# GpSimd makes the first chunk of the last layer's weights within the first attention, and VectorE moves every sixth row's words

## The chip, the cores and the metric

The kernel runs on all 8 cores of one Trainium2 chip; each core computes its share of the queries and nothing is exchanged between them. TensorE (PE) multiplies, VectorE (DVE), ScalarE (ACT) and GpSimd (POOL) work beside it, and SyncE (SP) issues most transfers. The metric is the device time in microseconds of the slowest core, as the median of several runs.

## The reference

Two layers, each an attention over a context and a feed-forward part. What matters here, cut from the reference:

```python
# first attention: 16 heads of 16, queries and keys rounded to 8 bits, softmax rounded to 8 bits
attn = jnp.einsum('bhqd,bhkd->bhqk', q, k)
attn = jax.nn.softmax(attn.astype(jnp.float32), axis=-1)
attn = _fq_unsigned(attn, axis=-1)
out = jnp.einsum('bhqk,bhkd->bhqd', attn, v)
...
# weights of the last feed-forward part, in groups of 64
w = w_fp32.astype(jnp.bfloat16)
w_g = w.reshape(-1, g)
scale = jnp.clip(jnp.mean(jnp.abs(w_g), axis=-1, keepdims=True), 1e-08, None)
q = jnp.clip(jnp.round(w_g / scale), -1, 1)
w_hat = (q * scale).reshape(w.shape)
return w + jax.lax.stop_gradient(w_hat - w)
```

A core has 256 of the 2048 queries, so two tiles of 128, and all 2048 keys of the first attention.

## The kernel before

The program is a row of blocks, and in each block every engine has its own list of instructions, in the order in which the loops write them; semaphores join the lists, and a block ends for all engines together. Four stages follow one another: keys and values (to 63.7 us in the profile), the first attention (to 168.8), its projection and the first feed-forward part (to 215.5), and the second layer (to the end).

**The first attention** (`l0_attention`) has 32 rows: 16 heads by two tiles, numbered n = 0 to 31. A row is 128 queries by 2048 keys. TensorE makes its scores in two halves into three slots of PSUM (`score`, L937); VectorE multiplies each half by the key steps and takes the largest (`scale`, L996), and makes the bias of the exponential; ScalarE takes the exponential to 8 bits (`exp`, L1026); TensorE transposes pairs of bytes as words of 16 bits (`turn`, L947); VectorE or ScalarE moves the words out of PSUM (`move_words`, L911 on VectorE, L913 on ScalarE); GpSimd spreads the bytes to bf16 (L1073); TensorE multiplies by the values (`weigh`, L961). In one pass of TensorE's loop stand the scores of row n, the turn of row n - 3 and the weighing of row n - 5. VectorE's pass n moves the words of row n - 4, where that is its to do, ahead of the scores of row n. `by_vec` says whose it is: every third row (`BY_VEC` = 3: rows 2, 5, ... 29) and row 30 are VectorE's, and the rest ScalarE's; row 31 is done apart. Of key steps (`kstep_wide`, 1 MB for a head, that is for two rows) three are held. SP issues those of head h only when VectorE has scaled both rows of head h - 3, and behind each a piece of 0.5 to 0.75 MB of the second layer's weights, until there are no more (`load_fold`). GpSimd's loop over the rows has other work between them: at row 4 a bias, at rows 8, 12 and 16 a conversion of ternary weights, at row 20 a mask, and at row 14 the load of the last layer's weights.

**The groups.** Those weights (`g_w`, six chunks of 128 x 1024) are loaded by two transfers that GpSimd issues (`load_groups`, L610 and L612): 1 MB in 2048 pieces of 512 bytes, and 0.5 MB. Each chunk then goes through VectorE's sums and scales (`group_sums`, L620, waits for both transfers; `group_scales`, L628 to L630), GpSimd's quotients, rounded to 8 bits (`round_quotients`, L638 and L639), ScalarE's Sign (`signs`, L645), GpSimd's three steps (`detour`, L653 to L655), TensorE's transposes (`turn_groups`, L664) and ScalarE's moves. VectorE takes the sums of chunks 0 and 1 between its last rows of the attention and both scales at its end. GpSimd makes chunks 0 to 3 in the feed-forward stage, always the quotients of the next chunk ahead of the three steps of this one; chunks 4 and 5 follow in the second layer. ScalarE's Sign of chunk 2 stands between the first tile's `f_qT` (L1167) and the rounding of the second tile's rows (L1162).

Of the kernel before, what the change touches and what calls it, by code (L numbers as in the profile page):

```python
# [632 lines left out]
def round_quotients(k, pool, n):  # L633

    two = n % 2
    link = chain(pool, k.g_quotient_steps, n)
    pool.wait_ge(k.g_scaled, n + 1)
    link(pool.tensor_tensor(k.g_hat[:, two], k.g_w[:, n], k.g_inv[:, n].unsqueeze(2).to_broadcast([P, NGR, GROUP]), ALU.mult))  # L638
    pool.tensor_scalar(k.g_q8[:, two], k.g_hat[:, two], 1.0, 0.0, ALU.mult, ALU.add).then_inc(k.g_rounded, 1)  # L639


def signs(k, act, n):

    act.wait_ge(k.g_rounded, n + 1)
    act.activation(k.g_hat[:, n % 2], k.g_q8[:, n % 2], ACT.Sign).then_inc(k.g_signed, 1)  # L645


def detour(k, pool, n):

    hat, w = k.g_hat[:, n % 2], k.g_w[:, n]  # L650
    link = chain(pool, k.g_detour_steps, 2 * n)
    pool.wait_ge(k.g_signed, n + 1)
    link(pool.tensor_tensor(hat, hat, k.g_scale[:, n].unsqueeze(2).to_broadcast([P, NGR, GROUP]), ALU.mult))  # L653
    link(pool.tensor_tensor(hat, hat, w, ALU.subtract))  # L654
    pool.tensor_tensor(w, w, hat, ALU.add).then_inc(k.g_made, 1)  # L655
    pool.wait_ge(k.g_made, n + 1)


def turn_groups(k, pe, n, to):

    pe.wait_ge(k.g_made, n + 1)
# [17 lines left out]
def l1_begin(k):  # L679
# [20 lines left out]
    (k.g_loaded, k.g_summed, k.g_scaled, k.g_quotient_steps, k.g_detour_steps, k.g_rounded, k.g_signed, k.g_made, k.g_turned, k.g_moved) = k.sems(  # L700
        "g", "loaded summed scaled quotient_steps detour_steps rounded signed made turned moved")
# [153 lines left out]
BY_VEC = 3  # L855
LOAD_ROW = 14
# [8 lines left out]
def l0_attention(k):  # L865
# [62 lines left out]
    with nc.Block() as block:  # L928
# [56 lines left out]
        def _(vec):  # L985
# [19 lines left out]
            for n in range(N0 + 3):  # L1005
                if n in (N0 + 1, N0 + 2):
                    group_sums(k, vec, n - N0 - 1, n - N0)
# [10 lines left out]
            group_scales(k, vec, 0, 2)  # L1018
# [33 lines left out]
        def _(pool):  # L1052
# [5 lines left out]
            for n in range(N0 - 1):  # L1058
# [3 lines left out]
                if n in (8, 12, 16):  # L1062
                    j = (n - 8) // 4
# [5 lines left out]
                if n == 20:  # L1069
                    prepare.mask(pool)  # L1070
                words_moved(pool, n)
# [13 lines left out]
def l0_project_ffn(k):  # L1085
# [62 lines left out]
    with nc.Block() as block:  # L1148
        @block.scalar
        def _(act):  # L1150
# [36 lines left out]
            signs(k, act, 0)  # L1187
# [127 lines left out]
        def _(pool):  # L1315
            round_quotients(k, pool, 0)
            for n in range(EARLY_GROUPS):
                if n + 1 < EARLY_GROUPS:
                    round_quotients(k, pool, n + 1)
                detour(k, pool, n)  # L1320
# [562 lines left out]
```

## Time and profile before

| what | value |
|---|---|
| median of 3 runs | 273.77 us (273.62 to 275.63) |
| time of the profiled execution | 274.68 us |
| its span on the slowest core, core 2 | 272.9 us (cores: 268.7 to 272.9) |
| busy in the span: PE, DVE, ACT, POOL | 73%, 77%, 61%, 52% |
| mean granted TensorE clock, the two dies | 0.898, 0.906 |

The span runs from the first to the last instruction of a core; the execution's own time is 1.8 us longer. Times inside the trace count from the span's start. An engine's busy share is a mean over stages in which different engines set the pace, so the views below are cut by stage.

### The profile page before, as it was taken

How to read it: one execution, taken by the hardware profiler on the slowest of the kernel's cores; microseconds unless marked ns; L12 is line 12 of the kernel's file. 1: busy time of each engine (PE TensorE's matmuls, PEld its weight loads, DVE VectorE, ACT ScalarE, POOL GpSimd, SP SyncE). 2: the span in 40 equal slices, each digit the busy share in tenths (PEclk: the TensorE clock that was granted, in tenths of full speed). 3: DMA queues.
4: the chain of work that ended last, by engine and by line, in shares of the span. 5: the costliest groups of instructions: out<-in, count | busy, mean ns of one | idle time of the engine just before them, and what ended most of it. 6: DMA issues, size and time to landing. Idle time of an engine off the chain costs nothing. (4 is left out here: it accounts for less than half of the span.)

```text
span 272.9 us, 4690 instructions; the slowest of 8 cores (268.7 to 272.9 us)
## 1 busy us (share of the span) xinstructions
PE 199.7 (73%) x1780; PEld 136.9 (50%) x1801; DVE 208.8 (77%) x409; ACT 167.4 (61%) x201; POOL 141.5 (52%) x96
## 2 busy tenths in 40 slices
PE   0679999344659566956586668874676899899995
PEld 0556865141335344534353456721264789566474
DVE  0489498667998989998989998962986346955885
ACT  1031948726999888888988892766863253546310
POOL 4000000031258594998896576999996393790000
PEclk9999889959977979797977979997777799999999
DMA  4999602952899997799986000400000000000001
GB/s 87 168 220 327 219 1 37 297 147 79 196 313 286 274 247 241 228 292 191 220 277 194 4 0 7 112 0 0 2 0 0 4 0 2 2 0 2 0 0 38
DMA packets 12981, 32.18 MB, mean 118 GB/s; under 512 B 1792, under 2 KB 8000, under 8 KB 10816
## 3 DMA queue, kind: packets, MB, share of 16 engines
q1 hardware_dynamic: 10624, 30.32, 38.8%
q0 software_dynamic: 2336, 1.57, 4.9%
q8 instruction: 14, 0.23, 0.3%
q14 instruction: 7, 0.06, 0.1%
HBM read 33.07 MB, written 0.39 MB: 123 GB/s over the span
## 5 line engine op out<-in xcount | busy, mean ns | idle before, releaser
L1073 POOL TENSOR_SCALAR probsT<-words 128x2048 bf16<-128x2048 uint8 x31 | 58.6, 1898 | 29.2 <-DVE words L911 14.4
L1026 ACT ACTIVATE probs<-scores,exp_bias 128x2048 uint8<-128x2048 f32 x32 | 63.9, 1997 | 5.8 <-DVE exp_bias L1002 5.7
L996 DVE CUSTOM_DVE_ANT_0 scores<-ps_s,kstep_wide,top_scores 128x1024 f32<-128x1024 f32 x32 | 43.0, 1344 | 6.3 <-PE ps_s L937 3.7
L937 PE MATMUL ps_s<-kT,qT 128*128 128x512 bf16 x113 | 40.5, 437 | 5.8 <-DVE top_scores L996 3.4
L996 DVE CUSTOM_DVE_ANT_0 scores<-ps_s,kstep_wide,q_step 128x1024 f32<-128x1024 f32 x32 | 40.9, 1279 | 2.3 <-PE ps_s L937 1.2
L947 PE MATMUL ps_w<-ident,probs 128*128 128x128 bf16 x244 | 22.3, 244 | 26.9 <-ACT probs L1026 19.0
L947 PEld LDWEIGHTS ps_w<-ident,probs 128*128 128x128 bf16 x244 | 18.0, 111 | 40.6 <-ACT probs L1026 23.3
L351 PE MATMUL ps_k<-w_qkv,condT 128*128 128x256 f32 x64 | 18.5, 454 | 9.0 <-DMA condT<-in_condT 9.0
L913 ACT ACTIVATE words<-ps_w 128x1024 uint16<-128x1024 uint16 x20 | 20.3, 1017 | 7.4 <-PE ps_w L947 7.4
L961 PEld LDWEIGHTS ps_o<-v_int,probsT 128*128 128x128 bf16 x512 | 18.3, 100 | 10.9 <-issue 4.5
L351 PEld LDWEIGHTS ps_k<-w_qkv,condT 128*128 128x128 f32 x64 | 14.7, 233 | 12.3 <-issue 9.6
L961 PE MATMUL ps_o<-v_int,probsT 128*128 128x16 bf16 x512 | 18.0, 171 | 1.5 <-ACT kvT L801 1.5
L504 POOL TENSOR_SCALAR vT<-vT 128x2048 bf16<-128x2048 int8 x1 | 2.9, 2873 | 30.1 <-DVE vT L590 30.1
L638 POOL TENSOR_TENSOR g_hat<-g_w,g_inv 128x1024 bf16<-128x1024 bf16 x6 | 12.3, 2044 | 8.9 <-POOLq L1148 6.5
L378 PE MATMUL ps_v<-condT,w_qkv 128*128 128x512 f32 x32 | 15.4, 627 | 0.0
L654 POOL TENSOR_TENSOR g_hat<-g_hat,g_w 128x1024 bf16<-128x1024 bf16 x6 | 13.4, 2233 | 0.5
L655 POOL TENSOR_TENSOR g_w<-g_w,g_hat 128x1024 bf16<-128x1024 bf16 x6 | 13.4, 2230 | 0.5
L937 PEld LDWEIGHTS ps_s<-kT,qT 128*128 128x128 bf16 x128 | 9.6, 104 | 7.7 <-DVE top_scores L996 5.8
L653 POOL TENSOR_TENSOR g_hat<-g_hat,g_scale 128x1024 bf16<-128x1024 bf16 x6 | 12.3, 2054 | 0.1
L152 DVE BATCH_NORM_STATS2 stats_ln<-x 128x6 f32<-128x256 f32 x8 | 3.3, 425 | 10.1 <-DMA x<-in_x 9.9
L501 POOL TENSOR_SCALAR q_rows<-q 128x512 bf16<-128x512 int8 x1 | 0.6, 618 | 18.9 <-DVE q L517 18.9
L1545 DVE TENSOR_TENSOR a_qr<-ps_aq,q_tab 128x512 f32<-128x512 f32 x8 | 5.5, 692 | 5.5 <-PE ps_aq L1672 5.4
(272 smaller groups left out, 459.3 us busy)
## 6 DMA issues: line engine op xcount, KB each, us to landing
kstep_wide<-kstep_rows_dram SPq DMA_DIRECT2D x16, 1024.0 KB, 7.9
condT<-in_condT SPq DMA_DIRECT2D x4, 512.0 KB, 11.8
w_o<-in_W_oH SPq DMA_DIRECT2D x4, 512.0 KB, 9.5
w<-in_L_ffn_w1T SPq DMA_DIRECT2D x1, 1024.0 KB, 16.0
w<-in_L_ffn_w2T SPq DMA_DIRECT2D x1, 1024.0 KB, 16.2
w<-in_L_ffn_w3T SPq DMA_DIRECT2D x1, 1024.0 KB, 17.9
g_w<-in_L_ffn_w_gate_up POOLq DMA_DIRECT2D x1, 1024.0 KB, 24.2
uqT<-in_W_uqT SPq DMA_DIRECT2D x1, 768.0 KB, 8.8
```

Of the source, the lines that this page charges most:

```text
L351: last = pe.matmul(ps_k[:, i, :], condT[:, b, tok], w[:, b, D:2 * D], start=(b == 0), stop=(b == KB - 1))
L378: last = pe.matmul(ps_v[n % 2][:], w[:, b, 2 * D + c * P:2 * D + (c + 1) * P], condT[:, b, j * 512:(j + 1) * 512], start=(b == 0), stop=(b ...
L638: link(pool.tensor_tensor(k.g_hat[:, two], k.g_w[:, n], k.g_inv[:, n].unsqueeze(2).to_broadcast([P, NGR, GROUP]), ALU.mult))
L654: link(pool.tensor_tensor(hat, hat, w, ALU.subtract))
L655: pool.tensor_tensor(w, w, hat, ALU.add).then_inc(k.g_made, 1)
L913: eng.activation(to, source, ACT.Copy).then_inc(words_by_act, 1)
L937: last = pe.matmul(ps_s[m % SLOTS][:, j * 512:(j + 1) * 512], k.qT[:, t, h, :], k.kT[:, h // HEADS, cols], start=True, stop=True)
L947: last = pe.transpose(to, words_of[:, b * P:(b + 1) * P], k.ident16[:])
L961: last = pe.matmul(k.ps_o[:, n * HD0:(n + 1) * HD0], probsT[:, n % BUFS, b, r, :], k.v_int[:, b, r, h * HD0:(h + 1) * HD0], start=(b + r = ...
L996: vec.tensor_tensor_reduce(rows[:, n % NEGS, half], ps_s[m % SLOTS][:], k.kstep[:, h % STEPS, half], k.q_step[:, t, h:h + 1], -3e38 if c = ...
L1026: act.activation(probs[:, n % BUFS, :], rows[:, n % NEGS, :], ACT.Exp, bias=bias[:, n % BUFS:n % BUFS + 1], accum_out=k.expsum[:, n:n + 1] ...
L1073: pool.tensor_scalar(probsT[:, n % BUFS], flat(words[:, n % WORD_BUFS]).bitcast(U8).rearrange("p (b n r) -> p b r n", r=2, n=P), 1.0, 0.0, ...
```

## The change

The first chunk of the groups (chunk 0) is made by GpSimd alone inside the first attention. A new function `first_group` has six steps of one instruction each; they stand ahead of GpSimd's rows 10, 14, 18, 22, 26 and 30. A step that clips between -1 and 1 takes the place of ScalarE's Sign. The load of all six chunks moves from GpSimd's row 14 to its row 2, the three conversions from rows 8, 12, 16 to rows 3, 5, 7, and the mask from row 20 to row 9. VectorE takes sums and scales of chunk 0 at the head of its row 8; its reduction waits there for both transfers. In the feed-forward stage GpSimd begins with chunk 1 and ScalarE has one Sign less. `BY_VEC` becomes 6: VectorE moves the words of rows 5, 11, 17, 23, 29 and 30 and ScalarE 25 rows instead of 20.

```diff
+def first_group(k, pool, step):
+    hat, w = k.g_hat[:, 0], k.g_w[:, 0]
+    if step > 0:
+        pool.wait_ge(k.g_first_steps, step)
+    if step == 0:
+        pool.wait_ge(k.g_scaled, 1)
+        last = pool.tensor_tensor(hat, w, k.g_inv[:, 0].unsqueeze(2).to_broadcast([P, NGR, GROUP]), ALU.mult)
+    elif step == 1:
+        last = pool.tensor_scalar(k.g_q8[:, 0], hat, 1.0, 0.0, ALU.mult, ALU.add)
+    elif step == 2:
+        last = pool.tensor_scalar(hat, k.g_q8[:, 0], 1.0, -1.0, ALU.min, ALU.max)
+    elif step == 3:
+        last = pool.tensor_tensor(hat, hat, k.g_scale[:, 0].unsqueeze(2).to_broadcast([P, NGR, GROUP]), ALU.mult)
+    elif step == 4:
+        last = pool.tensor_tensor(hat, hat, w, ALU.subtract)
+    else:
+        last = pool.tensor_tensor(w, w, hat, ALU.add)
+    last.then_inc(k.g_first_steps, 1)
...
 def turn_groups(k, pe, n, to):
-    pe.wait_ge(k.g_made, n + 1)
+    if n == 0:
+        pe.wait_ge(k.g_first_steps, 6)
+    else:
+        pe.wait_ge(k.g_made, n)
...
-BY_VEC = 3
-LOAD_ROW = 14
+BY_VEC = 6
+LOAD_ROW = 2
+SUM_ROW = 8
+FIRST_STEP_ROW = 10
+STEP_ROWS = 4
...
             for n in range(N0 + 3):
-                if n in (N0 + 1, N0 + 2):
-                    group_sums(k, vec, n - N0 - 1, n - N0)
+                if n == SUM_ROW:
+                    group_sums(k, vec, 0, 1)
+                    group_scales(k, vec, 0, 1)
+                if n == N0 + 1:
+                    group_sums(k, vec, 1, 2)
...
-            group_scales(k, vec, 0, 2)
+            group_scales(k, vec, 1, 2)
...
-                if n in (8, 12, 16):
-                    j = (n - 8) // 4
+                if n in (3, 5, 7):
+                    j = (n - 3) // 2
...
-                if n == 20:
+                if n == 9:
                     prepare.mask(pool)
+                step, rest = divmod(n - FIRST_STEP_ROW, STEP_ROWS)
+                if step >= 0 and rest == 0:
+                    first_group(k, pool, step)
...
-            signs(k, act, 0)
             act.activation(k.unused[:, 0:1], k.ones[:, 0:1], ACT.Sqrt)
...
-            round_quotients(k, pool, 0)
-            for n in range(EARLY_GROUPS):
+            round_quotients(k, pool, 1)
+            for n in range(1, EARLY_GROUPS):
```

GpSimd's list in the first attention, from its row 0 on; `probsT<-words` is a row of the attention, `tern` a conversion, `g_w` the load. Before:

```order
L1073 TENSOR_SCALAR probsT<-words 128x2048 x4
L1068 TENSOR_TENSOR x<-x,bias_p 128x512
L1073 TENSOR_SCALAR probsT<-words 128x2048 x4
L1065 TENSOR_SCALAR tern<-tern 128x2048
L1073 TENSOR_SCALAR probsT<-words 128x2048 x4
L1065 TENSOR_SCALAR tern<-tern 128x2048
L1073 TENSOR_SCALAR probsT<-words 128x2048 x2
L610 DMA g_w<-in_L_ffn_w_gate_up 128x16x256
L612 DMA g_w<-in_L_ffn_w_proj 128x2x1024
```

And now:

```order
L1107 TENSOR_SCALAR probsT<-words 128x2048 x2
L610 DMA g_w<-in_L_ffn_w_gate_up 128x16x256
L612 DMA g_w<-in_L_ffn_w_proj 128x2x1024
L1107 TENSOR_SCALAR probsT<-words 128x2048
L1096 TENSOR_SCALAR tern<-tern 128x2048
L1107 TENSOR_SCALAR probsT<-words 128x2048
L1099 TENSOR_TENSOR x<-x,bias_p 128x512
```

The load stood behind 14 rows and stands behind two. Next, VectorE around the head of its row 8 (the first two lines end row 7; after the four of the groups come the first scores of row 8), with what each waits for, in the changed kernel:

```order
L1024 ISA scores,top_scores<-ps_s,kstep_wide,top_scores,q_step 128x1024 [waits at_scaled,at_exp_done,at_scored]
L1024 ISA top_scores 128x1
L620 TENSOR_REDUCE g_inv<-g_w 128x16 [waits g_loaded]
L628 TENSOR_SCALAR g_scale<-g_inv 128x16 [waits g_summed]
L629 TENSOR_SCALAR g_scale<-g_scale 128x16 [waits start_vec_steps]
L630 RECIPROCAL g_inv<-g_scale 128x16 [waits start_vec_steps]
L1024 ISA scores,top_scores<-ps_s,kstep_wide,q_step 128x1024 [waits steps_loaded1,at_exp_done,at_scored]
L1024 ISA top_scores 128x1
```

Before, these stood at the end of the stage, between the last copies of words and the end of VectorE's list:

```order
L620 TENSOR_REDUCE g_inv<-g_w 128x16
L911 COPY words<-ps_s 128x1024
L1017 CAST probsT<-ps_w 128x1024
L628 TENSOR_SCALAR g_scale<-g_inv 128x32
L629 TENSOR_SCALAR g_scale<-g_scale 128x32
```

Between the rows of scores, which take nothing from memory but key steps, VectorE's list now has a wait for GpSimd's two transfers. Last, GpSimd at the end of the attention and at the start of the next stage. Before, the last 11 rows follow one another:

```order
L773 TENSOR_TENSOR mask<-mask,g_q 128x256
L1073 TENSOR_SCALAR probsT<-words 128x2048 x11
L928 UNCONDITIONAL_BRANCH
L1314 UNCONDITIONAL_BRANCH
L638 TENSOR_TENSOR g_hat<-g_w,g_inv 128x1024
```

And now:

```order
L674 TENSOR_TENSOR g_hat<-g_hat,g_w 128x1024
L1107 TENSOR_SCALAR probsT<-words 128x2048 x4
L676 TENSOR_TENSOR g_w<-g_w,g_hat 128x1024
L1107 TENSOR_SCALAR probsT<-words 128x2048
L956 UNCONDITIONAL_BRANCH
```

The last step of chunk 0 stands between the row before last that GpSimd spreads and the last one (rows 29 and 30).

## Rows read from the trace of the kernel before

**Rows 1.** Busy time by engine (count), clock, DMA share, GB/s: first attention

```profile
63.70:168.80 105.10, 72.01 (x909) 45.46 (x921) 96.32 (x179) 88.74 (x92) 72.36 (x50) 0.87 0.74 198
```

**Rows 2.** Who waited for whom, 66 to 165 us: total, times, longest

```profile
DVE scores L996 <- PE ps_s L937: 3.7, 8, 0.8
...
DVE scores L996 <- DMA kstep_wide<-kstep_rows_dram: 1.1, 1, 1.1
```

**Rows 3.** VectorE in order of time: start, duration, instruction, idle time before

```profile
77.35 1.28 DVE L996 CUSTOM_DVE_ANT_0 scores<-ps_s,kstep_wide,q_step 128x1024 f32<-128x1024 f32 x1
...
80.08 0.68 DVE L911 COPY words<-ps_w 128x1024 uint16<-128x1024 uint16 x1
80.69 1.27 DVE L996 CUSTOM_DVE_ANT_0 scores<-ps_s,kstep_wide,q_step 128x1024 f32<-128x1024 f32 x1
...
87.00 1.28 DVE L996 CUSTOM_DVE_ANT_0 scores<-ps_s,kstep_wide,q_step 128x1024 f32<-128x1024 f32 x1
...
159.32 1.34 DVE L996 CUSTOM_DVE_ANT_0 scores<-ps_s,kstep_wide,top_scores 128x1024 f32<-128x1024 f32 x1
```

**Rows 4.** GpSimd in order of time: row 1, and the load's issue

```profile
76.55 1.90 POOL L1073 TENSOR_SCALAR probsT<-words 128x2048 bf16<-128x2048 uint8 x1 [0.99 <-ACT words L913]
...
116.21 1.39 POOL L610 DMA_DIRECT2D g_w<-in_L_ffn_w_gate_up  x1
```

**Rows 5.** DMA issues: KB each, median us from issue to landing

```profile
g_w<-in_L_ffn_w_gate_up POOLq DMA_DIRECT2D x1, 1024.0 KB, 24.2
...
g_w<-in_L_ffn_w_proj POOLq DMA_DIRECT2D x1, 512.0 KB, 29.7
```

**Rows 6.** The tile g_w on core 6, then on core 3: both transfers' landing

```profile
DMA to landing us min/median/max: 17.9/21.9/26.0
...
DMA to landing us min/median/max: 22.7/26.9/31.2
```

**Rows 7.** Queues (packets, MB, share): 69 to 93, 114 to 150, 124 to 126 us

```profile
q1 hardware_dynamic: 1574, 6.65, 96.6%
...
q0 software_dynamic: 2336, 1.57, 37.4%
...
q0 software_dynamic: 516, 0.26, 131.8%
```

**Rows 8.** SP's issues in order of time

```profile
80.19 0.33 SPq L231 DMA_DIRECT2D kstep_wide<-kstep_rows_dram  x1
80.56 1.44 SPq L754 DMA_DIRECT2D wqr<-in_W_qr_twice  x1
```

**Rows 9.** VectorE's sums and scales at the end of the attention

```profile
160.78 1.21 DVE L620 TENSOR_REDUCE g_inv<-g_w 128x16 f32<-128x1024 bf16 x1
...
166.16 0.49 DVE L628 TENSOR_SCALAR g_scale<-g_inv 128x32 bf16<-128x32 f32 x1
...
167.23 0.63 DVE L815 TENSOR_TENSOR cond_own<-ps_s,k_tabs 128x512 f32<-128x512 f32 x1
```

**Rows 10.** ScalarE: a copy of words and the next exponential

```profile
75.46 1.00 ACT L913 ACTIVATE words<-ps_w 128x1024 uint16<-128x1024 uint16 x1
76.37 2.00 ACT L1026 ACTIVATE probs<-scores,exp_bias 128x2048 uint8<-128x2048 f32 x1
```

**Rows 11.** GpSimd's last rows, one step of a chunk, TensorE's last weighing

```profile
162.67 3.94 POOL L1073 TENSOR_SCALAR probsT<-words 128x2048 bf16<-128x2048 uint8 x2 [0.77 <-DVE words L911]
...
189.06 2.12 POOL L655 TENSOR_TENSOR g_w<-g_w,g_hat 128x1024 bf16<-128x1024 bf16 x1
...
167.41 0.96 PE L961 MATMUL ps_o<-v_int,probsT 128*128 128x16 bf16 x32
```

**Rows 12.** Feed-forward stage: GpSimd, ScalarE and VectorE in order of time

```profile
173.84 1.06 POOL L639 TENSOR_SCALAR g_q<-g_hat 128x1024 int8<-128x1024 bf16 x1
...
184.97 1.06 ACT L645 ACTIVATE g_hat<-g_q 128x1024 bf16<-128x1024 int8 x1 [3.32 <-POOL g_q L639]
...
189.05 1.41 DVE L1273 SCALAR_TENSOR_TENSOR f_h<-ps_fh,f_level,f_sil 128x512 f32<-128x512 f32 x2 [6.75 <-ACT f_sil L1173]
```

More of the change, by code:

```diff
@@ L635, in round_quotients @@
     two = n % 2
-    link = chain(pool, k.g_quotient_steps, n)
+    link = chain(pool, k.g_quotient_steps, n - 1)
     pool.wait_ge(k.g_scaled, n + 1)
@@ L642, in signs @@
 def signs(k, act, n):
-    act.wait_ge(k.g_rounded, n + 1)
+    act.wait_ge(k.g_rounded, n)
     act.activation(k.g_hat[:, n % 2], k.g_q8[:, n % 2], ACT.Sign).then_inc(k.g_signed, 1)
@@ L650, in detour @@
     hat, w = k.g_hat[:, n % 2], k.g_w[:, n]
-    link = chain(pool, k.g_detour_steps, 2 * n)
-    pool.wait_ge(k.g_signed, n + 1)
+    link = chain(pool, k.g_detour_steps, 2 * (n - 1))
+    pool.wait_ge(k.g_signed, n)
     link(pool.tensor_tensor(hat, hat, k.g_scale[:, n].unsqueeze(2).to_broadcast([P, NGR, GROUP]), ALU.mult))
@@ L655, in detour @@
     pool.tensor_tensor(w, w, hat, ALU.add).then_inc(k.g_made, 1)
-    pool.wait_ge(k.g_made, n + 1)
+    pool.wait_ge(k.g_made, n)
+def first_group(k, pool, step):
[16 more added lines that the diff above has]
+    last.then_inc(k.g_first_steps, 1)
 def turn_groups(k, pe, n, to):
-    pe.wait_ge(k.g_made, n + 1)
+    if n == 0:
+        pe.wait_ge(k.g_first_steps, 6)
+    else:
+        pe.wait_ge(k.g_made, n)
     rows = flat(k.g_w[:, n])
@@ L699, in l1_begin @@
     k.w_o = k.sb_later("w_o", [P, H1, D], scope=k.folding)
-    (k.g_loaded, k.g_summed, k.g_scaled, k.g_quotient_steps, k.g_detour_steps, k.g_rounded, k.g_signed, k.g_made, k.g_turned, k.g_moved) = k.sems(
-        "g", "loaded summed scaled quotient_steps detour_steps rounded signed made turned moved")
+    (k.g_loaded, k.g_summed, k.g_scaled, k.g_quotient_steps, k.g_detour_steps, k.g_rounded, k.g_signed, k.g_made, k.g_turned, k.g_moved,
+     k.g_first_steps) = k.sems(
+        "g", "loaded summed scaled quotient_steps detour_steps rounded signed made turned moved first_steps")
     k.dq_loaded, k.biased, k.qk_loaded, k.qk_made, k.qk_moved, k.vo_loaded, k.vo_made, k.vo_moved = k.sems(
```

## The prediction

> **What bounds the kernel now.** I first read where the time lies: the first attention takes 105.1 of 272.9 us, and in it VectorE is busy for 96.3 us, more than any other engine [rows 1]. The next view is who waited for whom there: VectorE stood 3.7 us behind TensorE's scores and 1.1 us behind one transfer of key steps [rows 2], and nothing else holds it. So VectorE sets the pace, and what is put into its order is paid in full. I number the rows of the attention 0 to 31 as the loops do. In VectorE's order of time row 5 starts at 77.35 and takes 2.73 us; a copy of words adds 0.61 (80.08 to 80.69); row 8 starts at 87.00, and row 31 ends at 159.32 + 1.34 = 160.7 [rows 3].
>
> **The load of the groups, moved from GpSimd's row 14 to its row 2.** GpSimd runs behind VectorE. It ends row 1 at 76.55 + 1.90 = 78.45 [rows 4], when VectorE is in its row 5, and only then can it issue the two transfers; the second follows 1.39 us later [rows 4]. VectorE now asks for both at the head of its row 8. Without the copy of row 2 it gets there at 77.35 + 3 x 2.73 = 85.5. That leaves the load 7 us. Before, the two took 24.2 and 29.7 us to land [rows 5], and the second took 26.0 on core 6 and 31.2 on core 3 [rows 6]. This is the first wait that the change adds, and everything of VectorE from row 8 on is queued behind it; TensorE has three slots of scores and stops soon after, and ScalarE and GpSimd with it.
>
> When does it land? By the landings of before: 79.8 + 29.7 = 109.5, over the cores 105.8 to 111.0. By the work that the 16 engines have: from 69 to 93 us SP's queue alone holds them at 96.6% and moves 6.65 MB in 24 us, 3.5 us for a MB [rows 7]. What SP issued by 78.45, two sets of 3.25 MB (key steps, uqT and ukT), is 11.4 us of work; begun at about 71.5, it leaves 4.5 us. Two more sets follow, at 80.2 (1.75 MB, 6.1 us) [rows 8] and, as VectorE ends its row 7, now at 85.6 (1.5 MB, 5.3 us). After that SP issues nothing, as its next set waits for VectorE's row 9. That is 15.9 us. The load itself held 37.4% of the engines for 36 us, 13.5 us of work [rows 7]. Together 29.4 us, so 107.9, and the load comes last because its many small packets outnumber SP's. The two ways agree within 2 us; I take 108, call it L. The low end is a load that is served before all else: 78.45 + 13.5 = 92; 516 packets in 2 us, the best stretch of its queue [rows 7], would bring 2304 in 8.9 us, which is sooner still but leaves out that it begins late. The high end is 111.
>
> The Trainium skill (DMA: Bandwidth & Descriptors, Queues, rings and completion order) says that each DMA engine takes turns between queue rows, a whole packet of some 9 to 17 descriptors at a time. By that rule the load gets about half of each engine while SP has work, and would finish after 27 us, at 105.5, instead of last; the sum would be 2.5 us less. The trace's order (q0 gets most where q1 is quiet) does not tell the two apart.
>
> **Sums and scales within row 8.** VectorE sums the first chunk (1.21 us [rows 9]) and makes its scales; three such instructions took 166.16 to 167.23, 1.1 us [rows 9]. So row 8 starts at L + 2.3 = 110.3 instead of 87.0: **+23.3 us**. The same work leaves the end of the stage, where it filled a gap ahead of a copy that waits for TensorE anyway; I give nothing for that.
>
> **Fewer copies on VectorE.** From row 8 to the end of row 31 it took 73.7 us [rows 3]: 24 rows, eight copies at 0.61 and about 3.8 us of waits. Now there are four copies (of rows 5, 11, 17 and 23). The waits on scores stand in the rows whose turn had to wait for VectorE's late copy, so about half should go, and the wait of 1.1 for key steps too, as it fell while the load held the engines; I take 1.9 of waits, between 0 and 3.8, a low clock of TensorE after its long idle time included. That gives 73.7 - 4 x 0.61 - 1.9 = 69.4: **-4.3 us**. ScalarE gets the copies. Its row is an exponential of 2.0 and a copy that puts the next one off by 0.91 (75.46 to 76.37) [rows 10]: in six rows 6 x 2.0 + 5 x 0.91 = 16.6 us, against VectorE's 6 x 2.73 + 0.61 = 17.0. It stays hidden, by under 0.1 us in a row. If that cover is gone, each row takes 2.9 to 3.0 and the 4.3 shrink to 1 or 2.
>
> **GpSimd's six steps.** They go ahead of rows 10, 14, ... 30, about 2 us each. In four rows it needs 4 x 1.9 + 2.1 = 9.7 us and has 11.3, so five of them are hidden, and so are the conversions and the mask that moved forward. The sixth is not: it stands between row 29 and row 30. GpSimd ran these two rows back to back from 162.67 to 166.6, and TensorE began to weigh the last two rows at 167.41 [rows 11]. A step of 2.12 [rows 11] puts GpSimd's end at 168.7: **+1.3 us** (0.5 to 2.1) before the stage can end.
>
> **The feed-forward stage.** GpSimd no longer begins with chunk 0. Before, ScalarE came to its third Sign at 181.6, waited 3.32 us for GpSimd's quotients, and rounded the second tile's rows only after it; VectorE stood idle for 6.75 us behind what followed [rows 12]. With chunk 0 done, the quotients of chunk 2 are the second pair that GpSimd makes, and the second pair of before ended at 173.84 + 1.06 = 174.9 [rows 12]. So the wait goes whole: **-3.3 us**. What is late next on ScalarE is nothing until its fourth Sign, whose quotients are then also long there. Dropping the first Sign (1.06 us) earlier in the stage gives nothing, as the next wait there ends with VectorE's variances. From here on nothing is moved: groups 4 and 5 are untouched, and the last stage keeps its length.
>
> **The sum**: +23.3 - 4.3 + 1.3 - 3.3 = +17.0 us, or, with L open, L - 91. On the profiled execution's own 274.7 us that is 291.7; the median of the runs is 273.8, 0.9 less, so I predict **290.8 us**.
>
> **Rivals.**
> - The load lands early because it isn't last in the engines: L between 92 and 101, so +1 to +10 and 275 to 284 us. For it speaks that 516 packets went through in 2 us where SP was quiet; against it that nothing landed in under 26 us on any core, in a stretch with less of SP's work. Chance 0.10.
> - Faster than before: the load is in by the time VectorE comes to row 8. Then row 8 starts at 85.5 + 2.3 = 87.8, and the change is 0.8 - 4.3 + 1.3 - 3.3 = -5.5: 268.3 us. It decides at L = 91 (no change) and 88 (1% faster). It needs a load of 7 to 9 us, against 24 to 31 seen [rows 5, 6]. Chance 0.05. The Trainium skill (DMA: Bandwidth & Descriptors, Anatomy of one DMA) prices such a transfer at 2.0 us plus its bytes over 436 GB/s; for 1.57 MB that makes 5.6 us as an estimate, and would make this rival true. The trace's 24.2 and 29.7 us speak against it here.
> - The wait comes and a second bound with it: ScalarE, with 25 of 31 copies and a wait for TensorE's transposes here and there, sets the pace (24 rows at 3.0 are 72 us instead of 69.4, +2.6), or the key steps, whose transfers share the engines with the load, are late again after the stall. Over 296 us. Chance 0.05.
> - The forecast, L between 101 and 112: 284 to 296 us. Chance 0.80.
>
> **How the numbers follow.** The range is 280 to 296: the forecast's own with part of the early landing, and with 2 us of the unknown waits above L = 109. A measurement of this kernel can tell about 1% from no change, 271 to 276.5 us. Faster 0.05 is the second rival; the same 0.04, the lowest part of the first; slower 0.91.
>
> **What would show it.** In the profile after, VectorE must have one idle stretch of about 22 us ahead of the reduction of the first chunk, released by the load of g_w, with TensorE, ScalarE and GpSimd idle in most of it, and the load must land at 101 to 112. Between that and the end of row 31 must lie about 69 us. GpSimd's last rows must have the addition of chunk 0 between them. ScalarE's third Sign must have no idle time ahead of it. The prediction is wrong if the reduction finds its data there; wrong in a term if the rows after the stall still take 3.07 us, or if the Sign waits on.

## The result, and the profile after

The changed kernel takes **296.0 us** (median of 4 runs, 292.9 to 298.42) against 274.55 us for the kernel before on the same chip (4 runs): a ratio of 1.0684, 95% interval 1.0595 to 1.0774. The prediction was 290.8 us with a range of 280 to 296, so the median stands on its upper edge. Of the four runs, two (298.14 and 298.42 us) fell in a slower state of the chip that some executions of any kernel show, so every ratio here is taken from the other, fast runs and need not be the quotient of the two medians. The profiled execution took 292.9 us, with a span of 291.1 us on core 3, which is the core shown unless another is named. The profiled execution before took 274.7 us, so there are 18.2 us to place.

First the first attention with what now stands in it, by windows (the columns are those of [rows 1]):

```profile
63.70:186.60 122.90, 71.38 (x895) 43.57 (x894) 93.89 (x174) 91.57 (x96) 82.09 (x56) 0.82 0.62 169
```

The stage is 17.8 us longer, while VectorE works 2.4 us less in it than in [rows 1] and TensorE 0.6 us less. Nobody's work grew by what was lost; it is a wait. The list of who waited for whom (63 to 190 us) names it:

```profile
DVE g_inv L620 <- DMA g_w<-in_L_ffn_w_proj: 19.9, 1, 19.9
...
DVE scores L1024 <- PE ps_s L965: 4.7, 8, 1.3
```

In VectorE's order of time, which answers to [rows 3]:

```profile
85.48 1.34 DVE L1024 CUSTOM_DVE_ANT_0 scores<-ps_s,kstep_wide,top_scores 128x1024 f32<-128x1024 f32 x1 [0.33 <-PE ps_s L965]
...
106.73 1.22 DVE L620 TENSOR_REDUCE g_inv<-g_w 128x16 f32<-128x1024 bf16 x1 [19.90 <-DMA g_w<-in_L_ffn_w_proj]
...
108.57 1.26 DVE L1024 CUSTOM_DVE_ANT_0 scores<-ps_s,kstep_wide,q_step 128x1024 f32<-128x1024 f32 x1
...
177.28 1.34 DVE L1024 CUSTOM_DVE_ANT_0 scores<-ps_s,kstep_wide,top_scores 128x1024 f32<-128x1024 f32 x1
```

Row 7 ends at 86.8; the sum of the first chunk stands 19.90 us behind the load, and row 8 starts at 108.57 where it started at 87.00. Over the eight cores that wait is 18.0 to 20.8 us. GpSimd issued the load at 78.54, when it had ended its row 1 (78.45 in [rows 4]), and SP's issues stop within the wait, because its next set of key steps waits for VectorE's row 9:

```profile
78.54 1.39 POOL L610 DMA_DIRECT2D g_w<-in_L_ffn_w_gate_up  x1
79.93 0.71 POOL L612 DMA_DIRECT2D g_w<-in_L_ffn_w_proj  x1
```

```profile
86.86 0.34 SPq L231 DMA_DIRECT2D kstep_wide<-kstep_rows_dram  x1
87.24 0.47 SPq L781 DMA_DIRECT2D uvT<-in_W_uvT  x1
115.40 0.33 SPq L231 DMA_DIRECT2D kstep_wide<-kstep_rows_dram  x1
```

The landings (in the line of the tile g_w, the least and the most are its two transfers) took 24.3 and 26.8 us, and the last ends at 106.7:

```profile
DMA to landing us min/median/max: 24.3/25.5/26.8
```

The end of the attention answers to [rows 9] and [rows 11], GpSimd first and VectorE after it:

```profile
182.49 2.12 POOL L676 TENSOR_TENSOR g_w<-g_w,g_hat 128x1024 bf16<-128x1024 bf16 x1
184.57 1.90 POOL L1107 TENSOR_SCALAR probsT<-words 128x2048 bf16<-128x2048 uint8 x1
```

```profile
184.73 1.76 DVE L628 TENSOR_SCALAR g_scale<-g_inv 128x16 bf16<-128x16 f32 x1
186.53 0.17 DVE L629 TENSOR_SCALAR g_scale<-g_scale 128x16 bf16<-128x16 bf16 x1
...
186.91 0.63 DVE L840 TENSOR_TENSOR cond_own<-ps_s,k_tabs 128x512 f32<-128x512 f32 x1
```

The last step of chunk 0 stands between GpSimd's last two rows, and VectorE's tiny scale (128x16) lasts 1.76 us and ends when GpSimd's instruction does (184.57 + 1.90 = 186.47).

The 18.2 us by place, each as the difference of a stretch between two events on VectorE, core 3 after less core 2 before:

| stretch | before | after | difference |
|---|---|---|---|
| start to row 8 | 87.00 | 108.57 | +21.6 |
| row 8 to the end of row 31 | 73.66 | 70.05 | -3.6 |
| end of row 31 to the next stage's first instruction | 8.20 | 9.91 | +1.7 |
| from there to the first a_qr of the second layer (216.81 before, 234.99 now) | 47.95 | 46.46 | -1.5 |
| from there to the end of the span | 56.1 | 56.1 | 0.0 |

The two cores are the slowest of their executions, and they are not the same one. Core 3 itself took 71.44 us before for the second stretch and 46.79 for the fourth, so against itself it gained 1.4 and 0.3 us there. At the medians over the eight cores the two stretches changed by -3.5 (73.56 to 70.06) and -2.8 us (46.8 to 44.0).

### The profile page after: what moved, and what is told of

Its sections match the earlier page's. It is cut to its first block and busy times, and to the rows that moved or that the text cites. A ratio compares the mean times of both kernels' runs of the same rounds, so it can differ in the third digit from the quotient of the medians.

```text
span 291.1 us, 4712 instructions; the slowest of 8 cores (284.1 to 291.1 us)
## 1 busy us (share of the span) xinstructions
PE 200.0 (69%) x1801; PEld 136.8 (47%) x1801; DVE 204.7 (70%) x407; ACT 169.8 (58%) x205; POOL 141.5 (49%) x97
## 3 DMA queue, kind: packets, MB, share of 16 engines
q0 software_dynamic: 2336, 1.57, 3.9%
## 5 line engine op out<-in xcount | busy, mean ns | idle before, releaser
L975 PEld LDWEIGHTS ps_w<-ident,probs 128*128 128x128 bf16 x244 | 17.2, 108 | 60.1 <-issue 30.0
L965 PE MATMUL ps_s<-kT,qT 128*128 128x512 bf16 x128 | 42.2, 417 | 4.1 <-DVE top_scores L1024 2.7
L941 ACT ACTIVATE words<-ps_w 128x1024 uint16<-128x1024 uint16 x25 | 25.4, 1016 | 3.3 <-PE ps_w L975 3.3
L989 PEld LDWEIGHTS ps_o<-v_int,probsT 128*128 128x128 bf16 x512 | 17.7, 99 | 11.6 <-POOL probsT L1107 2.9
L351 PE MATMUL ps_k<-w_qkv,condT 128*128 128x256 f32 x64 | 17.4, 433 | 8.3 <-DMA condT<-in_condT 8.1
L620 DVE TENSOR_REDUCE g_inv<-g_w 128x16 f32<-128x1024 bf16 (+1 forms) x5 | 7.1, 1426 | 19.9 <-DMA g_w<-in_L_ffn_w_proj 19.9
L989 PE MATMUL ps_o<-v_int,probsT 128*128 128x16 bf16 x512 | 17.9, 171 | 2.9 <-ACT kvT L826 1.5
L638 POOL TENSOR_TENSOR g_hat<-g_w,g_inv 128x1024 bf16<-128x1024 bf16 x5 | 9.5, 1900 | 14.0 <-POOLq L1182 10.6
L378 PE MATMUL ps_v<-condT,w_qkv 128*128 128x512 f32 x32 | 14.5, 597 | 0.0
L655 POOL TENSOR_TENSOR g_w<-g_w,g_hat 128x1024 bf16<-128x1024 bf16 x5 | 11.8, 2360 | 0.4
L654 POOL TENSOR_TENSOR g_hat<-g_hat,g_w 128x1024 bf16<-128x1024 bf16 x5 | 11.8, 2358 | 0.4
L653 POOL TENSOR_TENSOR g_hat<-g_hat,g_scale 128x1024 bf16<-128x1024 bf16 x5 | 9.5, 1895 | 3.3 <-ACT g_hat L645 3.3
## 6 DMA issues: line engine op xcount, KB each, us to landing
w<-in_L_ffn_w1T SPq DMA_DIRECT2D x1, 1024.0 KB, 13.3
g_w<-in_L_ffn_w_gate_up POOLq DMA_DIRECT2D x1, 1024.0 KB, 24.3
```

The costliest lines, as they stand in the source:

```text
L351: last = pe.matmul(ps_k[:, i, :], condT[:, b, tok], w[:, b, D:2 * D], start=(b == 0), stop=(b == KB - 1))
L378: last = pe.matmul(ps_v[n % 2][:], w[:, b, 2 * D + c * P:2 * D + (c + 1) * P], condT[:, b, j * 512:(j + 1) * 512], start=(b == 0), stop=(b ...
L941: eng.activation(to, source, ACT.Copy).then_inc(words_by_act, 1)
L965: last = pe.matmul(ps_s[m % SLOTS][:, j * 512:(j + 1) * 512], k.qT[:, t, h, :], k.kT[:, h // HEADS, cols], start=True, stop=True)
L975: last = pe.transpose(to, words_of[:, b * P:(b + 1) * P], k.ident16[:])
L989: last = pe.matmul(k.ps_o[:, n * HD0:(n + 1) * HD0], probsT[:, n % BUFS, b, r, :], k.v_int[:, b, r, h * HD0:(h + 1) * HD0], start=(b + r = ...
```

## The experiments

Times are medians; each ratio is to the kernel before on the same chip, with its 95% interval. Every case says which kernel its diff starts from.

**e2: the copies alone.** From the kernel before.

```diff
-BY_VEC = 3
+BY_VEC = 6
```

> The kernel before with BY_VEC = 6 alone: VectorE moves the words of every sixth row. By my theory VectorE sets the pace and loses five copies of 0.61 us and about half of its waits for scores: from row 8 to the end of row 31 70 us instead of 73.7, and 269.5 to 271 us in all. Rival: ScalarE becomes the bound (25 copies): no gain, 273 to 275 us, with VectorE waiting for scores in most rows.

Measured: 272.83 against 275.46 us, 0.9913 (0.9875 to 0.9951). The part of the change that takes work from VectorE is a small gain by itself, 2.4 us. The last half row of scores starts at 152.4 to 156.5 us over the cores (157.2 to 160.0 before), but on four of them part of that is lost before the stage ends (below, TensorE's clock).

**e3: the load alone.** From the kernel before; the sums stay at the end of the attention, so nothing waits for the load.

```diff
-LOAD_ROW = 14
+LOAD_ROW = 2
```

> The kernel before with the load at GpSimd's row 2 instead of row 14 and nothing else; nothing waits for it before the end of the attention. By my theory the place of the load costs nothing by itself: 273 to 275.5 us, with at most 1 to 2 us of waits for kstep_wide near rows 10 to 14, about what is lost near row 24 now. Rival (the load starves the key steps): VectorE waits 4 us or more for kstep_wide and the time is over 277 us.

Measured: 279.37 us, 1.0131 (1.003 to 1.0232). My theory had this too cheap. The rival's time (over 277 us) came, but with 2.8 us of waiting for key steps on the slowest core and not 4 or more. The load lands after 36.9 and 49.1 us here:

```profile
g_w<-in_L_ffn_w_gate_up POOLq DMA_DIRECT2D x1, 1024.0 KB, 36.9
...
g_w<-in_L_ffn_w_proj POOLq DMA_DIRECT2D x1, 512.0 KB, 49.1
```

```profile
DVE scores L996 <- DMA kstep_wide<-kstep_rows_dram: 2.8, 1, 2.8
DVE scores L996 <- ACT probs L1026: 2.3, 2, 1.2
```

**e1: the sums ten rows later.** From the changed kernel: VectorE asks for the load at row 18 instead of 8.

```diff
-SUM_ROW = 8
-FIRST_STEP_ROW = 10
-STEP_ROWS = 4
+SUM_ROW = 18
+FIRST_STEP_ROW = 20
+STEP_ROWS = 2
```

> The changed kernel, but VectorE takes chunk 0's sums and scales at row 18 instead of row 8, and GpSimd's six steps stand ahead of rows 20, 22, ... 30; the load stays at GpSimd's row 2. If the 19.9 us of waiting ahead of the reduction are the slowdown (my theory), VectorE comes to row 18 at about 114 us, after the landing at 107, the wait is gone, and the time is 268 to 272 us (273.8 - 3.6 for the copies + 1.8 for the sums + 1.7 at the end of the attention - 1.5 to 3.3 in the feed-forward stage). Rival: the early load itself starves the key steps that share the DMA engines with it; then VectorE waits for kstep_wide in rows 10 to 14 and the time stays over 278. Second rival: GpSimd's steps, now two rows apart, hold up its own rows: 274 to 278, with VectorE or TensorE waiting for probsT.

Measured: 287.12 us, 1.0447 (1.0368 to 1.0527). The first rival's time (over 278 us) came, though with 3.9 us in three waits for key steps against 10.6 for the load itself. My theory said that row 18 comes after a landing at 107 and meets no wait. It fell:

```profile
131.33 1.22 DVE L620 TENSOR_REDUCE g_inv<-g_w 128x16 f32<-128x1024 bf16 x1 [10.58 <-DMA g_w<-in_L_ffn_w_proj]
```

The load, issued at the same time, lands at 131.3 and not at 107. Over the eight cores this wait is 5.8 to 15.0 us. The landing is no fixed point: it depends on whether VectorE goes on.

**e4: the same with every third copy on VectorE.** From e1, with BY_VEC = 3.

> As e1_sums_late, but with BY_VEC = 3 as before. It prices chunk 0 within the attention by itself: + 1.8 for the sums and scales in VectorE's order, + 1.7 at the end, - 1.5 to 3.3 in the feed-forward stage: 272 to 276 us, and 3 to 4 us above e1_sums_late. If the early chunk is worth its 3.3 us in full, it is at 271 or below.

Measured: 288.9 us, 1.0483 (1.0389 to 1.0577). Between the ratios of e1 and e4 the copies are worth 0.4%, about 1 us, beside the wait, and 2.4 us without it in e2; the intervals of e1 and e4 overlap.

**e6: SP's other transfers later.** From the changed kernel: the pieces that SP issues with the key steps (w_o, uqT, ukT, wqr, uvT) begin five heads later; key steps are untouched.

```diff
+FOLD_LATE = 5
...
-                prepare.load_fold(sp, h - STEPS)
+                if h - STEPS >= FOLD_LATE:
+                    prepare.load_fold(sp, h - STEPS - FOLD_LATE)
```

> The changed kernel, but the eight pieces of the second layer's weights that SP issues behind the key steps come five heads (ten rows) later, so that beside the load SP's queue has key steps alone. If SP's traffic sets the landing, the load lands at 97 to 102 us instead of 107, VectorE waits 10 to 15 us instead of 19.9, and the time is 286 to 291. Rival: GpSimd's queue is slow by itself; the landing stays at 105 to 108, the wait at 19 or more, and the time at 293 to 297.

Measured: 287.28 against 277.16 us, 1.0404 (1.0321 to 1.0488). Landings of 20.9 and 22.2 us; the wait is 15.6 us (13.7 to 15.6 over the cores) instead of 19.9:

```profile
104.42 1.22 DVE L620 TENSOR_REDUCE g_inv<-g_w 128x16 f32<-128x1024 bf16 x1 [15.55 <-DMA g_w<-in_L_ffn_w_proj]
```

**What sets the landing.** The two queues (SP's q1, GpSimd's q0; packets, MB, share of the 16 engines) from the load's issue to its landing, in the changed kernel (78.5, its first issue, to 106.7), in e1 (80.4, its second, to 131.3) and in e6 (82, its second, to 104.4):

```profile
q1 hardware_dynamic: 794, 4.66, 58.9%
q0 software_dynamic: 2336, 1.57, 40.2%
```

```profile
q1 hardware_dynamic: 2032, 11.55, 72.2%
q0 software_dynamic: 2336, 1.57, 25.3%
```

```profile
q0 software_dynamic: 2336, 1.57, 59.2%
q1 hardware_dynamic: 321, 2.24, 27.4%
```

The load's own packets take 40.2% of 28.2 us, 25.3% of 50.9 and 59.2% of 22.4: 11.3, 12.9 and 13.3 us. SP's take 16.6, 36.7 and 6.1 us. The sums (27.9, 49.6, 19.4) say that the engines were busy nearly all of the time, so the load lands when its own work and what SP puts beside it are done. In the changed kernel that is all that SP has, and the load does come last, as its last 5.7 us (101 to 106.7) show:

```profile
q0 software_dynamic: 474, 0.55, 56.9%
q1 hardware_dynamic: 7, 0.02, 1.2%
```

It does not come last whatever SP has. In e3, where VectorE never waits for it, it landed at 129.8 while SP's queue held the engines at 95.8% in the 4.8 us before and 75.7% in the 3.2 us after. What SP has is decided by VectorE: while VectorE waits, SP stops and the load lands after 27 us; while it works, SP goes on and the load takes 49 (e3) or 51 us (e1).

The Trainium skill (DMA: Bandwidth & Descriptors, Queues, rings and completion order) says that an engine takes turns between queues, a whole packet of some 9 to 17 descriptors at a time. The prediction had read that rule as half of the time each; for e1 that would be a landing after some 26 us, and the trace says 50.9. The load's share of the time is 25.3% there against SP's 72.2%; SP's packets in the profile are 5.7 KB each and the load's 0.67 KB. In number the two are near each other over the whole window of e1 (2032 of SP, 2336 of the load), but not within it: 226 and 458 in 80 to 85 us, 255 and 38 in 125 to 131.3. The load's 2336 are its single pieces and not the page's packets, so what the turns are is not shown here, only that they are not halves of the time.

**e9: the wait alone.** From the kernel before: load at row 2, and the sums of chunk 0 at row 8. Chunk 0 is not made earlier and VectorE's copies stay at every third row.

```diff
-LOAD_ROW = 14
+LOAD_ROW = 2
+SUM_ROW = 8
...
-                if n in (N0 + 1, N0 + 2):
-                    group_sums(k, vec, n - N0 - 1, n - N0)
+                if n == SUM_ROW:
+                    group_sums(k, vec, 0, 1)
+                if n == N0 + 2:
+                    group_sums(k, vec, 1, 2)
```

> The kernel before with only two things of the change: the load at GpSimd's row 2 and VectorE's reduction of chunk 0 at its row 8 (chunk 1's one row later than before). No steps of GpSimd in the attention, BY_VEC = 3. If the stall is the whole slowdown and the other parts nearly cancel (in the changed kernel -3.6, +1.7 and -1.5 us), this kernel shows a wait of 18 to 21 us, a landing near 107, and 1.07 to 1.08 of the kernel before, 294 to 299 us. Rival: part of the slowdown is in GpSimd's steps; then it is at 1.055 or below.

Measured: 296.2 against 275.04 us, 1.0754 (1.0686 to 1.0823), with a wait of 17.7 to 21.6 us over the cores; on the slowest:

```profile
110.60 1.22 DVE L620 TENSOR_REDUCE g_inv<-g_w 128x16 f32<-128x1024 bf16 x1 [21.61 <-DMA g_w<-in_L_ffn_w_proj]
```

The early load with the wait for it makes the whole slowdown. Everything else in the change (copies, chunk 0 made early) is worth about -0.7% on top, from two ratios whose intervals overlap.

**e7: no wait left.** From the changed kernel: e1's sums and e6's transfers together.

> Both edits together: sums at row 18, steps ahead of rows 20 to 30, and SP's weights ten rows later. With key steps alone beside it the load needed 30 us (the kernel before, from 116 on), so it should land at 108 to 112, before VectorE's row 18 at 114: no wait ahead of the reduction, none or little for kstep_wide, and 270 to 275 us against 287 of e1_sums_late. If the wait of e1_sums_late is of another kind, it stays above 280.

Measured: 276.67 against 277.16 us, with runs of 273.7 to 277.9; there is no interval for it, so a gain of 1% is neither shown nor excluded. The load lands after 23.9 and 29.4 us, and the sum of the first chunk finds it there at 117.10:

```profile
117.10 1.21 DVE L620 TENSOR_REDUCE g_inv<-g_w 128x16 f32<-128x1024 bf16 x1
```

So taking the wait away takes the slowdown away: with e1's sums alone the kernel was 4.5% slower, with e6's transfers alone 4.0%. A gain from chunk 0 made early is not seen beyond the 0.9% of the copies.

**e5: a small load of its own.** From the changed kernel: 256 KB for chunk 0 with its own semaphore at row 2, the rest at row 14, the sum at row 14.

```diff
+REST_ROW = 14
-SUM_ROW = 8
+SUM_ROW = 14
-FIRST_STEP_ROW = 10
-STEP_ROWS = 4
+FIRST_STEP_ROW = 14
+STEP_ROWS = 3
...
-    vec.wait_ge(k.g_loaded, 2 * DMA)
+    if first == 0:
+        vec.wait_ge(k.g_first_loaded, DMA)
+    else:
+        vec.wait_ge(k.g_loaded, 2 * DMA)
```

> The changed kernel, but chunk 0 has a transfer and a semaphore of its own (0.25 MB, at GpSimd's row 2), and the other 1.25 MB follow at row 14 as before. VectorE's sums of chunk 0 stand at row 14, GpSimd's steps ahead of rows 14, 17, ... 29. The theory after e1_sums_late: the landing is a matter of what SP's queue puts on the engines, so a sixth of the load lands within 25 us, by row 14, and no stall is left. Then 275.5 - 2.5 (copies, as e2_copies_only) + 1.8 (sums) + 0 to 1.7 (end of the attention) - 1.5 to 3.3 (feed-forward) = 271 to 275 us. Rival: even the small transfer waits for SP's weights to be done; VectorE then waits 5 us or more ahead of the reduction and the time is over 278.

Measured: 279.73 against 277.16 us, 1.0107 (1.0019 to 1.0195). The small load lands 10.9 us after its issue (6.3 to 15.6 over the cores) and nobody waits for it, so this also takes the wait away, without touching SP:

```profile
g_w<-in_L_ffn_w_gate_up POOLq DMA_DIRECT2D x1, 256.0 KB, 10.9
```

It is still no gain: the time is 1.1% above the kernel before, with fewer copies included.

**e8: the steps of chunk 0 two rows earlier.** From the changed kernel, so that the last step is no longer between GpSimd's last two rows.

```diff
-FIRST_STEP_ROW = 10
+FIRST_STEP_ROW = 8
```

> The changed kernel with the six steps ahead of rows 8, 12, ... 28, so that none stands between rows 29 and 30. If the sixth step is what lengthened the end of the attention (from the end of row 31's scores to VectorE's first instruction of the next stage 9.9 us instead of 8.2), that goes back to 8.2 to 8.8, and VectorE's L628 in it, 1.76 us in the changed kernel where GpSimd still spread row 30, takes 0.2 to 0.5. Time 1 to 2 us below the changed kernel's. Rival: the end is longer because TensorE's clock is low there; then it stays at 9.5 or more and L628 alone gets shorter.

Measured: 294.81 against 277.16 us, 1.0672 (1.0582 to 1.0762). On core 4, the profile's slowest, GpSimd ends its rows at 188.3, and VectorE's scale takes a tenth of what it took:

```profile
182.69 5.63 POOL L1107 TENSOR_SCALAR probsT<-words 128x2048 bf16<-128x2048 uint8 x3
```

```profile
188.27 0.16 DVE L628 TENSOR_SCALAR g_scale<-g_inv 128x16 bf16<-128x16 f32 x1
188.47 0.17 DVE L629 TENSOR_SCALAR g_scale<-g_scale 128x16 bf16<-128x16 bf16 x1
```

From the end of row 31 to the next stage it has 8.98 us, against 9.93 in the changed kernel and 8.02 before on the same core. Half of the 1.9 us that the last step cost there comes back; the time of the kernel does not show it. The slow scale is a small part of it: in the changed kernel the stretch is 9.91 to 9.93 us on three of the cores where the scale took 1.76 us (0, 3 and 4), and still 9.7 us on the three where it took 0.22 to 0.27 us (2, 5 and 6).

**e10 and e11: TensorE kept at work.** Four matmuls whose result nobody reads, ahead of the next stage: e10 on e2, e11 on e7 (with its steps on rows 18 to 28).

```diff
+                    keep_warm(pe, ps_s[1][:, 512:1024], k.ident16[:], k.kT[:, 0, 0:512], 4)
```

> The kernel before with BY_VEC = 6 and four more warming multiplications behind the last preparations of the keys, ahead of the weighing of the last two rows. In e2_copies_only four of eight cores began the next stage at half clock (the multiplication L1337 3.78 us instead of 1.99), in the kernel before none. If that is what kept the copies' gain at 2.4 us instead of 3.7 or more, at most one core shows 3.78 and the ratio falls from 0.991 to 0.98 to 0.987. Rival: the clock falls for what TensorE did earlier; four cores or so stay at half clock and the ratio stays at 0.991, or gets worse by the 0.5 to 0.9 us that the multiplications take.

Measured: 274.15 against 275.04 us, 0.9942 (0.9903 to 0.9981). All eight cores have the full clock at the start of the stage (1.99 us for its eight matmuls), and nothing more is gained than in e2. The edit has a price of its own: the way from the end of row 31 to the next stage is 9.2 to 12.1 us over the cores, where e2's four cores at the full clock took 8.1 to 8.6.

> A version that should beat both kernels: as e7_folds_and_sums_late (load at row 2, SP's weights ten rows later, sums at VectorE's row 18, BY_VEC = 6), with GpSimd's steps ahead of rows 18, 20, ... 28 and the four warming multiplications. No wait ahead of the reduction; L628 and L629 at 0.2 us; the Sign of chunk 2 without idle time. If the clock at the start of the next stage holds, 0.975 to 0.985 of the kernel before; if it falls on most cores as in e7 (seven of eight), 0.99 to 1.0.

Measured: 276.25 us, 1.0003 (0.9959 to 1.0046). The output of this kernel is not the reference's, and the cause is not known, so its time is told but no conclusion hangs on it.

**e12: a better version.** From e2: ScalarE's third Sign, with its wait of 3.3 us for GpSimd [rows 12], moved behind the second tile's gate.

```diff
-BY_VEC = 3
+BY_VEC = 6
...
-            signs(k, act, 2)
             round_rows(1)
             move_rows(1)
             silu(0)
             silu(1)
+            signs(k, act, 2)
```

> The kernel before with the copies of every sixth row on VectorE, and ScalarE's third Sign moved from between the heads' first moves and tile 1's rounding to after tile 1's gate. GpSimd first uses that Sign at its third detour, so ScalarE's wait of about 3.3 us for GpSimd ahead of tile 1's rounding has nobody behind it any more. Theory (that wait is what the stage's first tiles pay): about 3.3 us less than the copies alone, 268 to 270.5 us, a ratio of 0.975 to 0.982. Rival (the start of the stage at half clock, or another wait, takes its place): 0.986 to 0.992, as the copies alone. The profile tells: the idle time of VectorE for the intermediate of tile 1, 6.8 us in the kernel before, goes down by about 3 us only in the first case.

Measured: 273.31 against 276.82 us, 0.9894 (0.9803 to 0.9986): the lowest ratio of all, but its interval ends just below 1 and is too wide to tell it from e2's. The time therefore does not decide between the theory (0.975 to 0.982) and its rival (0.986 to 0.992, no more than the copies). The profile says more. The Sign comes later with no idle time ahead of it, and VectorE waits 2.9 to 3.1 us for the intermediate over the cores, where it waited 4.6 to 6.8 before (6.75 in [rows 12]); here core 1, ScalarE and then VectorE:

```profile
178.78 1.26 ACT L1173 ACTIVATE f_sil<-ps_fh,f_level 128x512 f32<-128x512 f32 x2
179.92 1.07 ACT L645 ACTIVATE g_hat<-g_q 128x1024 bf16<-128x1024 int8 x1
```

```profile
179.49 1.41 DVE L1273 SCALAR_TENSOR_TENSOR f_h<-ps_fh,f_level,f_sil 128x512 f32<-128x512 f32 x2 [3.10 <-ACT f_sil L1173]
```

From the first instruction of the stage (the reciprocal of expsum) to the first of the last stage (a_qr) e12 takes 44.1 to 45.4 us over the cores; e2 takes 45.5 to 47.7 and the kernel before 45.5 to 48.0. Part of the wait only moves: ScalarE's fourth Sign, which stood behind no wait before, now waits 3.98 us for GpSimd on core 1.

**TensorE's clock at the start of the feed-forward stage.** The same stretch in the changed kernel falls into two groups. Eight matmuls of the stage (L1370) tell which clock a core has: 1.99 us is the upper of its two levels, 3.58 to 3.78 the lower. The granted clock of these microseconds is 1.00 (2.4 GHz) on core 2 and 0.50 (1.2 GHz) on core 3; in the last 14 us of the attention it falls to 0.50 for some microseconds on every core, before the change too, and what differs is whether it is at 1.00 in the first microseconds of the stage. The first lines are by windows, for core 2 and core 3; then core 2 and core 3, TensorE and VectorE:

```profile
191.40:193.40 2.00, 1.97 (x10) 1.74 (x11) 1.79 (x6) 1.99 (x3) 0.72 (x2) 1.00 0.89 34
...
192.20:195.90 3.70, 3.70 (x10) 2.93 (x10) 1.30 (x4) 2.38 (x3) 2.98 (x3) 0.50 0.89 114
```

```profile
191.43 1.99 PE L1370 MATMUL ps_fh<-wp,attn_cols 128*128 128x256 f32 x8 [0.93 <-ACT attn_cols L1187]
```

```profile
188.87 0.35 DVE L1264 RECIPROCAL share<-expsum 128x32 f32<-128x32 f32 x1 [0.54 <-PEq L956]
...
231.86 1.49 DVE L1578 TENSOR_TENSOR a_qr<-ps_aq,q_tab 128x512 f32<-128x512 f32 x2 [2.37 <-PE ps_aq L1705]
```

```profile
192.18 3.78 PE L1370 MATMUL ps_fh<-wp,attn_cols 128*128 128x256 f32 x8 [0.93 <-ACT attn_cols L1187]
```

```profile
188.53 0.35 DVE L1264 RECIPROCAL share<-expsum 128x32 f32<-128x32 f32 x1 [0.54 <-PEq L956]
...
234.99 1.49 DVE L1578 TENSOR_TENSOR a_qr<-ps_aq,q_tab 128x512 f32<-128x512 f32 x2 [2.04 <-PE ps_aq L1705]
```

That is 42.99 us on core 2 and 46.46 on core 3. In the changed kernel cores 0, 2, 5 and 6 are at the upper level and take 42.8 to 43.1 us; cores 1, 3, 4 and 7 are at the lower and take 44.9 to 46.5. Before, all eight were at the upper one and took 46.8 at the median. In e2 four cores are at the lower one and take no longer (45.5 to 47.7, the others 46.3 to 47.5): there ScalarE's Sign waits for GpSimd anyway, and I take it that this wait absorbs the slow matmuls. What they cost in e2 shows ahead of the stage instead, in the way from the end of row 31 (9.0 to 10.4 us, the others 8.1 to 8.6). e12 fits: its core 4, at the lower level, starts the second tile's rounding 2.0 us later than core 1, and its fourth Sign then waits 1.76 us instead of 3.98. No run set the clock level by itself in a kernel without the wait. In e7 seven of eight are at the lower.

## Why the prediction was right or wrong, point by point

**What bounds the kernel, and the new wait: right.** A wait put into VectorE's order was paid in full; e9 shows that it makes the slowdown without the rest of the change. Row 8 was put off by 21.6 us, for 23.3 predicted: the load landed 1.3 us sooner than said, and the sums and scales took 0.5 us less.

**The landing: right in place and size.** L was 106.7 for 108. Its two parts were 16.6 us of SP's work, for 15.9, and 11.3 us of the load's own, for 13.5. That the load comes last, behind all that SP has issued, is what the last queue rows of the changed kernel show, and that SP has nothing to issue after row 7 is in its list. It holds because the wait stops SP; as a rule of the queues it fails in e3. The Trainium skill's rule, as the prediction applied it, gave 105.5; one landing does not tell 105.5 from 108, but e1, with a quarter of the time for the load, speaks against half of the time each. The prediction's low end, a load served before all else, was not reached even in e6.

**The early-landing rivals were weighed as if the landing were a free number.** The argument against the first, that nothing landed in under 26 us on any core, holds for the second transfer only: the first landed after 17.9 us on core 6 [rows 6]. One asked for a load of 7 to 9 us; the quickest that I saw took 19.6 to its last landing (a core of e6, with SP's queue at its quietest). It did not come true. What neither rival, nor my first theory after the result, had seen is that the landing and the wait are tied: without the wait the same load lands 25 us later (e1), and the early load costs 1.3% of its own even when nobody waits for it (e3).

**Sums and scales in row 8**: 1.84 us from the sum's start to row 8, for 2.3.

**Fewer copies: right, a little less.** -3.6 us for -4.3. ScalarE keeps pace. The waits, too, fell about as said: from row 8 to the end of row 31 VectorE stood 2.2 us in four waits for TensorE's scores and none for key steps, where it had stood 2.9 in seven and 1.1 for key steps; the prediction left 1.9. What it had too large was its start: its own parts (24 rows of 2.73, eight copies of 0.61, 3.8 of waits) make 74.2 us and not 73.7. By these parts the stretch comes to 69.9 us with four copies and 1.9 of waits, and it took 70.05. By themselves the copies are worth 0.9% (e2).

**The sixth step: right in size, incomplete in mechanism.** +1.7 us for +1.3. GpSimd's last row ends later, as said, and TensorE's last weighing waits for it, 0.24 us. On core 3 VectorE is held too: its 128x16 scale runs until GpSimd's instruction ends, which puts cond_own off. Across the cores that costs only 0.2 us of the 1.7. e8 moves the step away, the scale is back at 0.16 us and half of the cost goes; the rest is not placed.

**The feed-forward stage: the mis-sized term.** "So the wait goes whole: -3.3 us" came out at -1.5 us on the core that sets the time. The wait did go (the third Sign, at 204.45 on core 3, has no idle time ahead of it). At the medians over the cores the stage lost 2.8 us, near the forecast, but the core that sets the time is not a median one. On the four cores with TensorE at its upper level the stage is 3.8 us shorter than the median before. On the other four TensorE enters the stage at its lower level, and the first two groups of matmuls, then the first tile's rounding, come some 2 us later; the stage is 2 to 3.5 us longer there. While ScalarE waited for GpSimd, this cost nothing within the stage (e2); with that cover gone it is paid, as I read these traces. The prediction named a low clock only for the rows after the wait and put it at nothing here. e12, which takes the wait away without making chunk 0 early, gains 2 to 3 us in the stage (44.1 to 45.4 us, against 45.5 to 48.0) in the same manner. Why a core enters at one level or the other I did not settle: the number of cores at the lower one goes from none (before) to four (e2 and the changed kernel) and seven (e7), and e10, in which every core has the upper level, is no faster than e2.

**The median.** The prediction took 0.9 us off the profiled execution's time, as in the runs before. The runs after spread over 292.9 to 298.4 us and the profiled one is the lowest, so the median of all four stands 3.1 us above it. By the ratio (273.77 x 1.0684) the change takes the median that the prediction started from to 292.5 us, 1.7 above the 290.8.

**The sum is closer than its terms.** It missed by 1.2 us (18.2 for 17.0), because the start of row 8 came 1.7 us too high and the other terms together 2.9 too low. That these cancel is luck.

**Still open**: why chunk 0 made early with no wait left shows no gain (a loss of 1.1% in e5, undecided in e7). In e7 the last half row of scores starts 2 us later than in e2 (at the medians of the cores, 156.9 against 154.9), from the sum and scales within the rows and 0.7 us of key steps; the way from there to the next stage takes 11.5 us against 10.1 at the medians (9.4 on e2's best cores). That is 3.4 us, of which the shorter feed-forward stage (45.1 against 47.4) pays back 2.3. The places are seen in the traces, but no run took them apart.

## What to carry to other kernels

Before a transfer is asked for earlier, count not only the work in the queues ahead of it but what the waiting engine itself lets out: here the wait stopped the other queue and so made its own end, and a landing measured beside one traffic says nothing of another place. Number the rows of each engine apart (GpSimd's row 2 was VectorE's row 5) before saying how much time a load has. And when a wait is taken away, look for what it covered: the next thing in its shadow, here a TensorE at half its clock, takes part of the gain.

## What the runs showed of the hardware

- A load of 1.5 MB in 2336 small packets through GpSimd's queue landed 22.2 us after its second issue with 321 packets of SP beside it, 26.8 us with 794 (counted from the first issue), and 50.9 us with 2032; its own packets held the engines for 11 to 13 us in each. A load of 256 KB took 6.3 to 15.6 us over the cores (e5).
- A VectorE instruction on 128x16 elements took 1.76 us instead of 0.17 where a 1.90 us instruction of GpSimd ran beside it, and ended within 0.03 us of it (the changed kernel, core 3). In the kernel before the same line took 0.49 us and ended at 166.65, GpSimd's at 166.61 [rows 9, 11]. The Trainium skill (GPSIMD Engine Reference, Specifications) says that the two engines share interfaces to SBUF and contend for some forms of VectorE's instructions. The rows agree, and add that the small instruction ended with the large one, 1.6 us late; on all eight cores of that execution, where it took 0.22 to 1.92 us, it ended within 0.05 us of the GpSimd instruction that was running as it began (0.22 us on core 6, where it began at 184.63 and GpSimd's step ended at 184.81). VectorE's 128x1024 cast just before it on core 3 ran beside the same two GpSimd instructions in 1.23 us, as in the kernel before.
- Eight fp32 matmuls of 256 columns took 1.99 us on some cores and 3.58 to 3.78 us on others in the same execution, at granted clocks of 1.00 and 0.50 (the changed kernel, cores 2 and 3).
